# Cross-attention and mixture-of-experts block: token order, head moves, value fetches and norm order changed

### Which function is being tuned?

```python
Q = (layernorm(x) @ Wq.T + bq).reshape(bs, sl, 16, 32)      # K, V from ctx in the same way
score = einsum('bshd,bsgd->bshg', Q, K)                      # 16 x 16 per token
attn = einsum('bshg,bsgd->bshd', softmax(score), V).reshape(bs, sl, 512)
x = x + attn @ Wo.T + bo
h = layernorm(x)
scores = softmax(h @ gate_weight.T); topk_w, topk_idx = top_k(scores, 2)
x = x + sum_of_chosen_experts(h) + shared_expert(h)          # silu(gate) * up, then down; F = 352, shared 704
```

### Which lines change?

Within a half of 128 tokens the tokens go back to their natural order (8 neighbouring tokens share a slot), so the slot number runs over both halves; the staged heads are laid out so that one run of a move has 512 bytes and not 256. The values are fetched by 8 instructions of 64 KB in place of 16 of 32 KB, each with pieces of 128 bytes as before. The value store stands right behind the query moves in the SyncE queue. On ScalarE the second half's weights go out ahead of the copy of Z. On VectorE the first half's residual add and its statistics stand ahead of the second softmax, the second half's right behind it, and the weighing of the weight piece and the context's goes behind the second low part of Z.

```diff
-        q_st = sb("q_st", [ROWS, NJ, H, PAIR * NG], F16, one)
+        q_st = sb("q_st", [ROWS, NB32, H, SUB * NG * PAIR], F16, one)
...
-        q_parts = sb("q_parts", [P, 2, NJ, KC, PAIR * NG], F16, one)
+        q_parts = sb("q_parts", [P, 2, NB32, KC, SUB * NG * PAIR], F16, one)
...
-                dst = at_raw[:, :, s * P:(s + 1) * P].rearrange("p c (t j q) -> p q c j t", q=4, t=GT)[:, q]
+                dst = at_raw[:, :, s * P:(s + 1) * P].rearrange("p c (j q t) -> p q c j t", q=4, t=GT)[:, q]
...
-                src = v_d[bass.ds(i * BT, BT), :].rearrange("(s t g) (h d) -> s t h g d", s=SUB, t=GT, h=H)
-                for s in range(SUB):
-                    for t in range(GT):
-                        at = t // PAIR * HD + t % PAIR
-                        sp.dma_start(v_p[at:at + HD - t % PAIR:PAIR, s * NG:(s + 1) * NG, :], src[s, t]).then_inc(v_moved, 16)
+                src = v_d[bass.ds(i * BT, BT), :].rearrange("(n t) (h d) -> t h n d", t=GT, h=H)
+                for t in range(GT):
+                    at = t // PAIR * HD + t % PAIR
+                    sp.dma_start(v_p[at:at + HD - t % PAIR:PAIR, :, :], src[t]).then_inc(v_moved, 16)
...
                     move_keys(i)
                     move_queries(i)
+                    store_values(i)
...
-                if ahead:
-                    store_values(i)
...
-                        q_side, k_side = (st[:, s * NB32 + b].rearrange("p h (t g) -> p (h t) g", g=NG)[:, :, g] for st in (q_st, k_st))
+                        q_side, k_side = (st[:, b].rearrange("p h (t n) -> p (h t) n", t=PAIR)[:, :, s * NG + g] for st in (q_st, k_st))
...
-                    src = bank_ap(step)[:, c * BT:(c + 1) * BT]
-                    nc.scalar.activation(whole_[:, 2 * b + c, :], src, ACT.Identity,
+                    src = bank_ap(step)[:, c * BT:(c + 1) * BT].rearrange("p (n b t) -> p b t n", b=NB32, t=PAIR)
+                    nc.scalar.activation(whole_[:, 2 * b + c, :].rearrange("p (b t n) -> p b t n", b=NB32, t=PAIR), src, ACT.Identity,
                                          bias=bias[:, 2 * b + c:2 * b + c + 1], scale=scale)
-                    last = nc.scalar.activation(parts[:, HI, :, 2 * b + c, :], src.rearrange("p (j t) -> p j t", j=NJ), ACT.Identity,
+                    last = nc.scalar.activation(parts[:, HI, :, 2 * b + c, :].rearrange("p b (t n) -> p b t n", t=PAIR), src, ACT.Identity,
                                                 bias=bias[:, 2 * b + c:2 * b + c + 1], scale=scale)
...
                 weights_out(0, i)
+                weights_out(1, i)
                 if behind:
                     z_out(i)
-                weights_out(1, i)
-                if behind:
                     z_high(i, 1)
...
+                if behind:
+                    add_attended(i, (0,))
                 softmax(i, 1)
+                if behind:
+                    add_attended(i, (1,))
                 if ahead2:
                     wait_full(dve, "X1", i)
                     normalise_x(i + 2)
                 if behind:
-                    add_attended(i)
-                if behind:
                     normalise_out(i)
-                if weighs:
-                    weigh_piece(i, weighs)
...
                 if behind:
                     z_low(i, 0)
+                    logits_out(i)
+                    z_low(i, 1)
                 if ahead2:
                     weigh_context(i + 2)
                 if ahead:
                     spread_context()
-                if behind:
-                    logits_out(i)
-                    z_low(i, 1)
+                if weighs:
+                    weigh_piece(i, weighs)
```

More of the change, by code:

```diff
@@ L53 @@
 ROWS = 3 * HD + PAIR
-NJ = BT // (PAIR * NG)
 HI, LO = 0, 1
@@ L205, in build @@
         weigh_in = sb("weigh_in", [P, PIECE], F32, one)
-        q_st = sb("q_st", [ROWS, NJ, H, PAIR * NG], F16, one)
-        k_st = sb("k_st", [ROWS, NJ, H, PAIR * NG], F16, one)
+        q_st = sb("q_st", [ROWS, NB32, H, SUB * NG * PAIR], F16, one)
+        k_st = sb("k_st", [ROWS, NB32, H, SUB * NG * PAIR], F16, one)
         heads = sb("heads", [P, 2, KC, BT], F32, one)
@@ L211, in build @@
         v_rows = q_whole.rearrange("p c t -> p (c t)").rearrange("p (s d) -> p s d", s=SUB)
-        q_parts = sb("q_parts", [P, 2, NJ, KC, PAIR * NG], F16, one)
-        k_parts = sb("k_parts", [P, 2, NJ, KC, PAIR * NG], F16, one)
+        q_parts = sb("q_parts", [P, 2, NB32, KC, SUB * NG * PAIR], F16, one)
+        k_parts = sb("k_parts", [P, 2, NB32, KC, SUB * NG * PAIR], F16, one)
         v_p = sb("v_p", [P, SUB * NG, HD], F32, one)
@@ L822, in attend @@
                 if s == 0:
-                    pe.wait_ge(v_moved, (i + 1) * (SUB * GT * 16))
+                    pe.wait_ge(v_moved, (i + 1) * (GT * 16))
                 elif not (isinstance(i, int) and i == 0):
@@ L1197, in _ @@
             for rows_below, factor, size in ((copy8[0], ident[0:PAIR, 0:PAIR], MASK_Q), (copy8[1], other[:, :], 1.0)):
-                nc.scalar.activation(rows_below.rearrange("p j h (t q) -> p (j h) t q", t=PAIR), factor.unsqueeze(1).unsqueeze(3).broadcast_to([PAIR, NJ * H, PAIR, NG]),
+                nc.scalar.activation(rows_below.rearrange("p b h (t n) -> p (b h) t n", t=PAIR), factor.unsqueeze(1).unsqueeze(3).broadcast_to([PAIR, NB32 * H, PAIR, SUB * NG]),
                                      ACT.Copy, scale=size).then_inc(mask_ready, 1)
@@ L1385, in low_heads @@
                 hi, lo = (parts[:, part, :, 2 * b:2 * b + 2, :].rearrange("p j c t -> p c j t") for part in (HI, LO))
-                V.tensor_tensor(lo, whole_[:, 2 * b:2 * b + 2, :].rearrange("p c (j t) -> p c j t", j=NJ), hi, ALU.subtract).then_inc(done, 1)
+                V.tensor_tensor(lo, whole_[:, 2 * b:2 * b + 2, :].rearrange("p c (j t) -> p c j t", j=NB32), hi, ALU.subtract).then_inc(done, 1)
             def values_out(i):
@@ L1506, in split_attended, with add_attended @@
                     low(V, lo, raw, hi).then_inc(at_split, 1)
-            def add_attended(i):
+            def add_attended(i, subs=range(SUB)):
                 dve.wait_ge(x1_stored, i * 16)
-                for s in range(SUB):
+                for s in subs:
                     wait_full(dve, f"O{s}", i)
```

### What did one profiled run look like?

One profiled execution on the slowest core, in us unless ns is written; L12 is line 12 of the kernel. 1 busy time (PEld: TensorE's weight loads), 2 busy tenths in 40 slices (PEclk: granted clock), 3 DMA queues, 4 the chain that ended last, 5 costly groups with the idle time before them and its releaser, 6 DMA issues.

```text
span 1544.5 us, 34518 instructions
## 1 busy us (share of the span) xinstructions
PE 1362.4 (88%) x11395; PEld 1021.2 (66%) x11412; DVE 898.0 (58%) x1952; ACT 715.4 (46%) x1500; POOL 369.4 (24%) x480
## 2 busy tenths in 40 slices
PE   5789888877777888758999999999999999999998
PEld 4668777766666777645666765666666666666775
DVE  6887777777777777765876554332222222333666
ACT  6376656666666666653225433333333333332221
POOL 4421111111111111000247711111111111113555
PEclk9898988999998899869999999999999999999999
DMA  5545555555555555576676452222222222225997
GB/s 191 131 120 160 162 161 148 162 165 165 165 166 142 148 158 163 144 250 235 205 122 107 60 127 91 82 83 85 83 81 81 81 81 82 83 79 183 294 316 236
DMA packets 263942, 223.22 MB, mean 145 GB/s; under 512 B 185046, under 2 KB 193310, under 8 KB 263535
## 3 DMA queue, kind: packets, MB, share of 16 engines
q1 hardware_dynamic: 243272, 178.63, 41.0%
q0 software_dynamic: 12880, 35.47, 7.7%
q10 hardware_dynamic: 7734, 8.40, 1.8%
HBM read 129.30 MB, written 67.96 MB: 128 GB/s over the span
## 4 chain that ended last, share of the span: by engine, by line
PE 47%; SPq 29%; DMA 8%; DVE 7%; issue 6%; ACT 2%; POOL 1%; POOLq 0%; DVEq 0%; ACTq 0%
PE psum_a L729 25%; PE psum_b L729 18%; SPq L489 14%; SPq L519 10%; DMA value_rows<-heads 7%; PE psum_b L1019 2%; PE psum_b L1041 1%; DVE d_m L1708 1%; DVE wdn L1794 1%; DVE gate_act L1683 1%; DMA wgu_in<-expert_rows,pos_ix 1%; DMA heads<-in_wk_t 1%; DVE sh_t L1689 1%; SPq L480 1%; SPq L557 1%
## 5 line engine op out<-in xcount | busy, mean ns | idle before, releaser
L729 PE MATMUL psum_a<-wgu,zg_t 128*128 x1704 | 266.1, 313 | 2.1 <-DVE zg_t L1805 1.7
L729 PEld LDWEIGHTS psum_a<-wgu,zg_t 128*128 128x128 f16 x1704 | 165.5, 98 | 89.2 <-issue 10.3
L1087 ACT ACTIVATE at_raw<-psum_a 32x128 f32<-32x128 f32 x384 | 147.8, 385 | 54.5 <-PE psum_a L729 49.9
L729 PE MATMUL psum_a<-zt_in,wsgu 128*128 128x256 f16 x1536 | 170.8, 273 | 0.9 <-ACT y_sb L1310 0.8
L729 PEld LDWEIGHTS psum_a<-zt_in,wsgu 128*128 128x128 f16 x1536 | 149.0, 98 | 24.8 <-issue 6.6
L2028 POOL DMA_INDIRECT zg<-z_rows,gather_ix x71 | 67.2, 946 | 407.5 <-DVE gather_ix L1801 400.4
L1915 POOL TENSOR_SCALAR var_eps<-mv 128x1 f32<-128x1 f32 x64 | 22.8, 356 | 548.4 <-DVE mv L1375 390.3
L1810 DVE SCALAR_TENSOR_TENSOR silu<-psum_a,w_scale,silu 128x352 f32<-128x352 f32 x71 | 41.5, 584 | 189.4 <-ACT silu L1297 189.4
L729 PE MATMUL psum_b<-wdn,act_t 128*128 (+1 forms) x639 | 149.6, 379 | 1.6 <-DVE act_t L1817 1.6
L729 PE MATMUL psum_b<-wsdn,sh_t 128*128 128x512 f16 (+1 forms) x576 | 134.7, 388 | 17.4 <-DVE sh_t L1689 16.5
L1297 ACT ACTIVATE silu<-psum_a,w_scale 128x352 f32<-128x352 f32 x71 | 39.3, 553 | 200.9 <-PE psum_a L729 200.9
(11 more groups left out here) (247 smaller groups left out, 2395.6 us busy)
## 6 DMA issues: line engine op xcount, KB each, us to landing
expert_rows<-y_sb SPq DMA_DIRECT2D x71, 256.0 KB
k_st<-k_parts SPq DMA_DIRECT2D x192, 64.0 KB, 2.1
q_st<-q_parts SPq DMA_DIRECT2D x180, 64.0 KB, 2.1
wgu_in<-in_wgu_t SPq DMA_DIRECT2D x8, 1408.0 KB, 16.6
x_sb<-in_x SPq DMA_DIRECT2D x16, 512.0 KB, 4.1
cx_in<-in_ctx_t SPq DMA_DIRECT2D x16, 512.0 KB, 7.0
x_res<-in_x SPq DMA_DIRECT2D x16, 512.0 KB, 5.4
value_rows<-heads SPq DMA_DIRECT2D x16, 512.0 KB, 7.4
```

The lines of the kernel that those rows point to most:

```text
L729: return nc.tensor.matmul(o, l, r, start=start, stop=stop)
L1087: return nc.scalar.activation(o, i_, ACT.Copy)
```

### What were the times without the change?

| what | value |
|---|---|
| time, median of 3 runs | 1547.17 us (1545.26 to 1549.24) |
| profiled execution's own time | 1546.2 us |
| its span in the profile | 1544.5 us |
| mean granted TensorE clock | 0.945 |
| PE / DVE / ACT / POOL busy share of the span | 88% / 58% / 46% / 24% |
| chain of waits, by engine | PE 47%, SP queue 29%, DMA 8%, DVE 7%, issue 6% |
| chain of waits, largest lines | L729 43% (matmuls), L489 14% (head moves), L519 10% (value fetches), value_rows<-heads 7% (landing of the value store) |
| DMA packets | 263942, of them 185046 under 512 bytes |
| 345 to 410 us | PE 48.92, DVE 47.73, ACT 38.15 us busy of 65, granted clock 0.89, DMA share 0.54 |
| 840 us on (last 18 of the page's 40 slices) | PE busy 90% or more in each |

### What did the forecast say?

It took the SyncE queue's loop, about 41.4 us per attention pass, as the bound. Opened, a pass takes 32.9 + 3.5 = 36.4 us, 5 us less over about 15: 1547 - 75 = 1472, stated as 1474 us, range 1448 to 1512.

### Faster or slower?

The kernel now needs 6.5% less time.

| | before | after |
|---|---|---|
| median | 1547.38 us | 1447.78 us (1444.94 to 1449.55) |
| ratio | 1 | 0.9355, 95% interval 0.9333 to 0.9377 |
| profiled execution, its span | 1546.2, 1544.5 us | 1446.31, 1444.6 us |
| mean granted TensorE clock | 0.945 | 0.98 |
| attention pass, from the fetch starts of four successive passes near 300 us | 41.5 us | 34.1 us |

The change makes the kernel 6.5% faster, more than forecast; the median lies 0.2 us under the forecast range. The place is the attention: from the first fetch of pass 1 to that of pass 15 the queue took 664.67 - 90.33 = 574.3 us before and 568.55 - 88.06 = 480.5 us after. That is 93.8 of the 99.9 us by which the spans differ; 2.3 us more fall ahead of these passes and 3.8 us behind them.

A forecast was written before the change was run, and what follows sets the result against it.

The forecast's parts named there:

- The first limit: Attention passes: the SyncE queue's loop of fetch, moves, small loads and stores, value store and landing sets about 41.4 us each.
- The fetches: Value fetches in a pass, 12.16 us before: nothing saved if twice the size costs twice the issue, 6 us if the same.
- The moves: Head moves on the issuing queue, 7.85 + 7.78 us a pass: half as many runs, no gain counted.
- The landing of the store: Value store's landing in the queue's loop: 7.6 us, with the other stores' issue now running under it.
- The terms given for the new loop: Queue's loop after the change: fetch 6 to 12, moves 15.6, store 1, landing 7.6, about 31 to 37 us.
- The step that failed: Attention pass after the change: 32.9 us of TensorE plus 3.5 us of waits, 36.4 us, 5 us less.
- TensorE's need: TensorE's time in an attention pass without its waits: about 41.4 - 8.5 = 32.9 us.
- the waits left to it: TensorE's remaining waits a pass: about 2.5 us for routing and 1 us for the rest.
- The count of passes: Attention passes over which 5 us each is saved: about 15, 75 us in all.
- the expert phase: The phase outside the attention passes, taken as TensorE-bound: its time stays.
- The orders of VectorE and ScalarE: In the pass, weighing leaves the values' way and norms start earlier: routing wait shrinks from 5.2 to about 2.5 us.

### Why was the prediction wrong in size?

**The first limit was read rightly, the one behind it was not.** The prediction read the chain as a loop of the SyncE queue on itself (issue 16 value fetches, 24 head moves, the stores, wait for the value store to land, fetch again) of 41.4 us a pass, with TensorE not the limit, and said that halving the fetches and starting the store first would open it. That this loop opened is the main cause of the measured gain of 99.6 us: in the profile after, the queue has 1% of the chain instead of 29%, TensorE 80% instead of 47%, and a pass takes 34.1 us instead of 41.5. Making only the value store early gave 2.6% and a pass of 38.8 us; putting the 16 fetches back into the changed kernel gave back about a third of the gain (ratio 0.9577 instead of 0.9355) and a pass of 36.1 us with the queue in the chain again; the new orders of VectorE and ScalarE without the queue's changes gave nothing (ratio 1.0000). But the opened queue alone is worth only 2.9 of the 7.4 us a pass: with the early store and the 8 fetches, but with the engines' old orders and the copies of the attended sums as before, the pass took 38.6 us. The rest needed these copies, which the change makes shorter and which the prediction put at nothing: with them the pass fell from 38.6 to 34.1 us under the old orders, and from 36.2 to 34.1 us under the new ones. Short copies with the queue's loop still closed were not run.

**The fetches.** It left open whether a fetch of twice the size issues in the same time. It does: with the store put back at its old place, 8 fetches took 6.05 us where 16 had taken 12.16. Behind the early store they take 9.3 us, with six other transfers issued just ahead of them. That these slow the issue is not shown: 16 fetches at the same place took 12.66 us, only 0.5 us longer than before.

**The moves.** It counted no gain for runs of 512 bytes, and there is none in the issue: 7.7 us for 12 moves, 7.8 before. No run undid the longer runs alone, so what they are worth to the whole is not shown.

**The landing of the store.** It counted 7.6 us, as before. Going ahead of the five other transfers the store lands in a median of 3.4 us (7.6 before). That gave the queue slack, but the early store's place alone matters little once the fetches are halved: with the store put back alone the ratio was 0.9416 against 0.9355. The terms given for the new loop (6 to 12, 15.6, 1 and 7.6) add up to 30 to 36 us, not to 31 to 37; nothing in the forecast hung on that.

**The step that failed** is the pass of 32.9 + 3.5 = 36.4 us, TensorE's need and the waits left to it, from which 1474 us followed. Both terms were too large: 31.8 and 2.3 us were measured. The step left out the copies of the attended sums altogether: the new token order makes them write runs of 8 elements instead of single elements 64 bytes apart, 268 instead of 385 ns on ScalarE and 291 instead of 380 ns on VectorE, 24 and 8 times a pass, about 3.5 us. The diff showed the line; no row of the chain before did, as the queue's loop set the pass there and not the loop behind it, ScalarE copying, VectorE working its pass in order, TensorE attending. With that one line put back into the changed kernel the pass took 36.2 us and the kernel 1472.69 us, with TensorE busy 33.4 us and idle 2.8 us a pass. So the forecast of 36.4 us and 1474 us was, in number, that of the change without this line. That it fits so closely is in part luck: TensorE's busy and idle time add up to the pass in any case, and what set the pass there was the engines' chain, with ScalarE's copies 25.0% of it in 230 to 420 us, and not TensorE with a few waits as it was argued. The Trainium skill, SBUF — State Buffer, section "Door 1: The DMA port swizzle", says that consecutive accesses to the same 16-byte line run at full bandwidth and each crossing to a new line pays a penalty. By that rule, the trace agrees in direction: 385 against 268 ns for the same 128 elements per partition; that the lines are the reason was not tried by itself.

**TensorE's need** was read from a kernel in which it had idled 5.76 us ahead of routing and attending and ran them at 0.58 of its clock; now it idles 1.54 us there and is granted 1.00. So the need was no fixed size: with the copies' line put back it was 33.4 us again, at a granted clock of 0.91 to 0.95.

**The count of passes** made up for part of the miss: 5 us were counted over 15 passes, 75 us, where the 14 distances measured would give 70 us at 5 us each, and gave 93.8 us at a mean of 6.7 us. That the expert phase stays was right: 3.8 us of the gain lie behind the start of the last pass.

**The orders of VectorE and ScalarE** were credited with the shorter wait for the Z bank, the PSUM bank that routing reuses. The wait did shrink from 5.2 to 1.5 us, yet with the orders undone in the changed kernel it was only 2.6 us, and that cost 0.4%, within overlapping intervals (ratio 0.9389 against 0.9355). The orders matter only where the copies are long: 36.2 against 38.6 us a pass with strided copies.

So three limits lay close behind each other: the queue (41.4 us; 35.3 with only the fetches halved and 36.1 with only the store early), the engines' chain through the copies (38.6 us; 36.2 with the new orders; at most 34.1 with short copies), and TensorE at 34.1 us. The pass is close to the largest of them in each of these kernels, so the parts' gains don't add up.

### What carries over to other kernels?

When a chain closes on one queue, work out the length of the next loop behind it too, with every operation that the change shortens, on or off the present chain: the gain ends there, and a layout change can move that second limit as well. Put a transfer whose landing someone waits for first in its queue, and let the others issue under it. A gain off the limiting loop shows as a wait that moves: with the engine orders alone TensorE's wait went from the Z bank to the query moves, and the time stayed.

### What did the runs show of the hardware?

- Copying from PSUM and writing SBUF in single 4-byte elements 64 bytes apart cost ScalarE 385 ns against 268 ns in runs of 32 bytes, and VectorE 380 against 291 ns, for 128 elements on 32 partitions. Reading PSUM with a step of 32 bytes cost ScalarE nothing: the head splits, 256 elements, took 575 to 577 ns before and 562 to 573 ns with the new, strided reads.
- Where the fetch waits for the store's landing, its issue costs the same for 512 pieces of 128 bytes as for 256: 6.05 us for 8, 12.16 us for 16, about 0.76 us each. The Trainium skill, DMA: Bandwidth & Descriptors, section "Rules for kernel authors", says of many small transfers to coalesce them, as under 64 KB one pays mostly overhead. By that rule the trace agrees: with 64 KB instead of 32 KB a fetch, the issue of the same bytes took half the time.
- The 8 fetches take 9.3 us when they are issued right behind seven transfers of 512 KB, against 6.05 us when they wait for the last but one of these to land. For 16 fetches of 32 KB the same two places gave 12.66 and 12.16 us. Why only the larger fetches stretch was not tried by itself.
